# The mixture-of-experts stage of a two-layer kernel: how TensorE gets its 39 expert offsets into registers

## The chip, the cores and the metric

The kernel runs on one core of a Trainium2 chip. The metric is the device time of one execution of the whole program in microseconds (us). The core has five engines with an instruction stream each: TensorE (PE; its weight loads are listed as PEld), VectorE (DVE), ScalarE (ACT), GpSimd (POOL) and SyncE (SP). They run side by side and wait for one another by semaphores. Each has a sequencer that handles register instructions by itself; the trace lists those of TensorE as PEldq, and does not count them as busy time.

## The reference, cut to what matters

Two layers, each an attention part and a mixture of experts, over 2048 tokens of 128 numbers. The expert part picks, for each token, the 2 of 8 experts with the highest router score, and adds their two outputs with softmax weights:

```python
scores = jax.nn.softmax(xt @ Wg.T, axis=-1)
w, idx = jax.lax.top_k(scores, TOPK)                  # TOPK = 2 of E = 8
...
h = silu(einsum('td,ehd->teh', xt, W1)) * einsum('td,ehd->teh', xt, W3)
out = einsum('teh,edh->ted', h, W2)
y = einsum('te,ted->td', cw, out)                     # cw: the two weights of a token
```

The hidden width is 352 in the first layer and 256 in the second. The rest (a selective scan in the first layer, a linear attention in the second, layer norms and gates) is not touched by the change.

## The kernel before, in words

`build` runs the stages one after another, each in a block of its own whose end is a barrier of all engines: modulation, layer norm, the scan, layer norm, `moe("f0")`, then for the second layer layer norm, attention, layer norm and `moe("f1")`. The change is in `moe`, which is so built twice. The two copies share the names (the trace writes both as `..._f`), and differ in the width and in what is loaded beside them.

`moe` computes only the two experts that a token wants. The 4096 pairs of token and expert are sorted by expert and cut into NB = 39 blocks of 128 rows, each of one expert.

- TensorE turns the normalised tokens into rows (L304), ScalarE copies them out, and SP stores them in HBM as `h_rows` (L285).
- VectorE makes the plan (L453 to L520): the chosen experts, the place of each pair in the sorted list, and two tables. `which_i` (L513) holds for each of the 39 blocks the offset of its expert in the weight tensors, an integer of 4 bytes each, side by side in partition 0. `src` and `dest` (L520, L519) hold the row numbers for gathering and scattering. TensorE helps with 32 small matmuls (L317).
- TensorE waits for `which_i` and loads the 39 offsets into registers (L321 and L322, a Python loop that is written out). Its expert matmuls need them, since they address the weights with `ds(expert[b], width)`.
- GpSimd waits for `src` and gathers the rows of the first `AHEAD` = 6 blocks from HBM into the ring `xb` (L425). After that it does one scatter (L433) and one gather (L425) for each block, in this order: scatter b waits for block b's result `ob`, and gather b + 6 stands behind it.
- TensorE runs the blocks: `turn` transposes a gathered block (L329), `gate_up` makes the two hidden products (L336), `turn_hidden` transposes the hidden rows (L344), `down` makes the output (L353). The order is turn(0), turn(1), gate_up(0), and then for each i: turn(i + 2), gate_up(i + 1), turn_hidden(i), down(i - 1). Between them ScalarE (L394, L401) and VectorE (L535, L542, L547) take results out of PSUM.
- When all 39 blocks have been scattered, SP loads the rows back (`yb`, L292), and they are scaled, added and transposed onto `x` (L414, L563, L372, L567).

Of the kernel before, what the change touches and what calls it, by code (L numbers as in the profile page):

```python
# [16 lines left out]
P = 128  # L17
# [10 lines left out]
NE = 8  # L28
NB = 2 * T // P + NE - 1
# [11 lines left out]
def build(nc, a, out):  # L41
    top = ExitStack()
    with top:
        def sb(name, shape, dt=F32, on=top, **kw):
            return on.enter_context(nc.sbuf_tensor(name, shape, dt, **kw))
# [10 lines left out]
        def bank(b, n=1):  # L56
            return PS[:, b * CH:(b + n) * CH]
# [141 lines left out]
        def moe(tag, layer, width, den_eps, with_bias, gate_col, w1, w3, w2, weights_loaded, n_weights,  # L199
# [5 lines left out]
            with ctx:  # L205
                KC = -(-width // P)
# [14 lines left out]
                count = sb(f"count_{tag}", [P, 4, NE], on=ctx)  # L221
# [12 lines left out]
                which_i = sb(f"which_i_{tag}", [P, NB], I32, on=ctx)  # L234
# [46 lines left out]
                @block.sync  # L281
                def _(sp):
                    for c in range(NC):
                        sp.wait_ge(rows_ready, c + 1)
                        sp.dma_start(h_rows[c * CH:(c + 1) * CH].rearrange("(t p) d -> p t d", p=P),  # L285
                                     rows[:, c * TPC:(c + 1) * TPC, :]).then_inc(rows_stored, 16)
                    issue(sp, loads)
                    sp.wait_ge(scattered, 16 * NB)
                    for c in range(NC):
                        for k in range(2):  # L290
                            part = y_rows[k * T + c * CH:k * T + (c + 1) * CH]
                            sp.dma_start(yb[:, k, c * TPC:(c + 1) * TPC, :],  # L292
                                         part.rearrange("(t p) d -> p t d", p=P)).then_inc(y_loaded[c], 16)
                    if store is not None:
                        for c in range(NC):
                            tok = slice(c * CH, (c + 1) * CH)
                            sp.wait_ge(added, c + 1)
                            sp.dma_start(store[:, tok], x[:, tok]).then_inc(s_out, 16)
                        sp.wait_ge(s_out, 16 * NC)

                @block.tensor
                def _(pe):
                    for t in range(NT):
                        mm = pe.transpose(PS[:, ROWS_BANK * CH + t * P:ROWS_BANK * CH + (t + 1) * P],  # L304
                                          h[:, t * P:(t + 1) * P], ident[:])
                        if t % TPC == TPC - 1:
                            mm.then_inc(rows_psum, 1)
                    pe.wait_ge(both_ready, 1)
                    pe.matmul(bank(RANK_BANK)[:, 0:NE * NT], before_less_one[:], both[:].rearrange("p e t -> p (e t)"),
                              start=True, stop=True, skip_group_check=True)  # L310
                    pe.matmul(bank(RANK_BANK)[:, NE * NT:2 * NE * NT], ones_bf[:], both[:].rearrange("p e t -> p (e t)"),
                              start=True, stop=True, skip_group_check=True).then_inc(ranked, 1)
                    pe.wait_ge(val_ready, 2)
                    for k in range(NK):
                        if k % 8 == 0:
                            pe.wait_ge(row_known, k // 8 + 1)
                        mm = pe.matmul(bank(BACK_BANK)[:, 0:2 * NB], in_row[:, k, :],  # L317
                                       val[:, k].rearrange("p v b -> p (v b)"), start=(k == 0), stop=(k == NK - 1))
                    mm.then_inc(inverse_psum, 1)
                    pe.wait_ge(which_ready, 1)  # L320
                    expert = [pe.value_load(which_i[0:1, b:b + 1], min_val=0, max_val=(NE - 1) * KC * P)  # L321
                              for b in range(NB)]  # L322
                    pe.wait_ge(weights_loaded, n_weights)

                    def turn(b):
                        pe.wait_ge(gathered[b % RX], 16 * (b // RX + 1))
                        if b >= 1:
                            pe.wait_ge(xt_ready, b)
                        pe.transpose(bank(XT_BANK)[:, 0:P], xb[:, b % RX, :], ident[:]).then_inc(xt_psum, 1)  # L329

                    def gate_up(b):
                        pe.wait_ge(xt_ready, b + 1)
                        if b >= RH:
                            pe.wait_ge(hid_ready, b - RH + 1)
                        for j, (w, done) in enumerate(((w1, gate_ready), (w3, up_ready))):
                            pe.matmul(bank(GU_BANK + b % RH * 2 + j)[:, 0:width], xt[:, b % RT, :],  # L336
                                      w[:, ds(expert[b], width)], start=True, stop=True).then_inc(done, 1)

                    def turn_hidden(b):
                        pe.wait_ge(hid_ready, b + 1)  # L340
                        if b >= RH:
                            pe.wait_ge(hidt_ready, b - RH + 1)
                        for k in range(KC):
                            mm = pe.transpose(bank(HT_BANK + b % RH)[:, k * P:(k + 1) * P],  # L344
                                              hid[:, b % RH, k * P:(k + 1) * P], ident[:])
                        mm.then_inc(hidt_psum, 1)

                    def down(b):
                        pe.wait_ge(hidt_ready, b + 1)
                        if b >= 1:  # L350
                            pe.wait_ge(ob_ready, b)
                        for k in range(KC):
                            mm = pe.matmul(bank(OUT_BANK)[:, 0:P],  # L353
                                           hidt[:, b % RH, k * P:(k + 1) * P], w2[:, ds(expert[b] + k * P, P)],
                                           start=(k == 0), stop=(k == KC - 1))
                        mm.then_inc(down_ready, 1)

                    turn(0)
                    turn(1)
                    gate_up(0)  # L360
                    for i in range(NB + 1):
                        if i + 2 < NB:
                            turn(i + 2)
                        if i + 1 < NB:
                            gate_up(i + 1)
                        if i < NB:
                            turn_hidden(i)
                        if i >= 1:
                            down(i - 1)
                    for t in range(NT):  # L370
                        pe.wait_ge(z_ready, t + 1)
                        mm = pe.transpose(PS[:, t * P:(t + 1) * P], z[:, t % RT, :], ident[:])  # L372
                        mm.then_inc(zt_psum, 1)
# [1320 lines left out]
```

## Time and profile before

| | us |
|---|---|
| time, median of 3 runs | 856.81 (852.79 to 858.57) |
| time of the profiled execution | 852.95 |
| its span in the trace | 850.5 |

| engine | busy us | share of the span |
|---|---|---|
| TensorE, matmuls | 568.5 | 67% |
| TensorE, weight loads | 341.2 | 40% |
| VectorE | 533.3 | 63% |
| GpSimd | 474.2 | 56% |
| ScalarE | 341.3 | 40% |

No engine is busy all the time: the program is a chain of stages with different limits, so what a change in `moe` is worth is read from the stretches of `moe`, about 320 to 488 us for the first layer and 687 to 850 us for the second. In the rows below a start is in us from the start of the span. In brackets stand the idle time of that engine just before the instruction and what ended it; `<-issue` means that the engine waited for nothing that the profile shows as another engine's work, for instance its own sequencer.

### The profile page before, as it was taken

What the parts mean: (1) busy time and instruction counts of PE and PEld (TensorE: products, weight loads), DVE (VectorE), ACT (ScalarE), POOL (GpSimd) and SP (SyncE); (2) the same over time, 40 slices, a digit from 0 to 9 for tenths busy, and PEclk for the clock granted to TensorE, in tenths of its full rate; (3) what the DMA queues carried; (4) which work ended last, traced back from release to release, by engine and by line L of the source; (5) the groups of instructions that cost most, each with busy time, mean ns of one, the idle gap of its engine ahead of it and who ended that gap; (6) DMA issues with size and microseconds to landing.
All of it is one profiled execution on the core that took longest, in us unless ns stands there. A gap on an engine that the chain in (4) does not pass through costs nothing. (4 is left out here: it accounts for less than half of the span.)

```text
span 850.5 us, 8634 instructions
## 1 busy us (share of the span) xinstructions
PE 568.5 (67%) x2142; PEld 341.2 (40%) x2142; DVE 533.3 (63%) x875; ACT 341.3 (40%) x575; POOL 474.2 (56%) x371
## 2 busy tenths in 40 slices
PE   6770577766677864079999359996747651577772
PEld 3320122222222243057677237884234240466661
DVE  3666999999999737024344346998959362233333
ACT  5765543443434262023333264665213620122332
POOL 2154898998979910227676125774347002277771
PEclk9895789999999985579999688997978955699995
DMA  3000656443353166001111404000000010011115
GB/s 114 4 9 8 136 105 113 109 108 93 97 117 106 50 203 198 19 16 54 46 52 47 112 1 149 0 0 1 0 0 0 1 50 19 9 53 54 50 51 158
DMA packets 43974, 53.39 MB, mean 63 GB/s; under 512 B 6304, under 2 KB 28896, under 8 KB 43552
## 3 DMA queue, kind: packets, MB, share of 16 engines
q1 hardware_dynamic: 38944, 42.70, 19.1%
q0 software_dynamic: 4992, 10.23, 4.1%
q8 instruction: 18, 0.29, 0.1%
q14 instruction: 20, 0.16, 0.1%
HBM read 44.39 MB, written 8.52 MB: 62 GB/s over the span
## 5 line engine op out<-in xcount | busy, mean ns | idle before, releaser
L967 PE MATMUL PS<-prod,ident 128*128 128x512 f32 x256 | 135.0, 658 | 37.4 <-POOL prod L1032 33.0
L1032 POOL TENSOR_TENSOR prod<-st,cs 128x1024 f32<-128x1024 f32 x64 | 149.0, 2354 | 17.4 <-DVE st L1071 17.4
L1071 DVE TENSOR_TENSOR_SCAN st<-PS,st,db 128x512 f32<-128x512 f32 x128 | 155.5, 1265 | 0.0
L1003 ACT ACTIVATE PS<-delta,a_neg 128x512 f32<-128x512 f32 x128 | 88.1, 691 | 113.9 <-DVE st L1071 113.8
L433 POOL DMA_INDIRECT y_rows_f<-ob_f,dest_f x78 | 76.9, 986 | 81.3 <-DVE ob_f L547 62.7
L425 POOL DMA_INDIRECT xb_f<-h_rows_f,src_f x78 | 75.5, 968 | 61.9 <-DVE src_f L520 38.8
L336 PE MATMUL PS<-expert_w,xt_f 128*128 x312 | 102.4, 452 | 0.0
L394 ACT ACTIVATE sg_f<-PS 128x352 f32<-128x352 f32 (+1 forms) x78 | 33.1, 424 | 153.2 <-PE PS L336 153.2
L967 PEld LDWEIGHTS PS<-prod,ident 128*128 128x128 f32 x256 | 50.3, 206 | 98.4 <-POOL prod L1032 51.1
L542 DVE TENSOR_TENSOR hid_f<-sg_f,PS 128x352 f32<-128x352 f32 (+1 forms) x78 | 36.8, 472 | 71.3 <-PE PS L336 51.7
L329 PE MATMUL PS<-ident,xb_f 128*128 128x128 f32 x78 | 25.4, 325 | 77.0 <-issue 51.9
L535 DVE COPY xt_f<-PS 128x128 f32<-128x128 f32 x78 | 22.5, 289 | 74.7 <-PE PS L329 74.5
L336 PEld LDWEIGHTS PS<-expert_w,xt_f 128*128 128x128 f32 x312 | 55.3, 198 | 14.7 <-issue 1.8
L1348 POOL TENSOR_TENSOR half<-sq 128x512 f32<-128x512 f32 x32 | 41.2, 1290 | 31.0 <-ACT sq L1313 29.9
L353 PE MATMUL PS<-expert_w,hidt_f 128*128 x390 | 57.2, 278 | 1.6 <-DVE ob_f L547 1.6
L1057 DVE TENSOR_TENSOR db<-u,PS 128x1024 f32<-128x1024 f32 x44 | 52.6, 1196 | 1.3 <-PE PS L959 1.3
L353 PEld LDWEIGHTS PS<-expert_w,hidt_f 128*128 128x128 f32 x390 | 50.3, 194 | 2.3 <-issue 2.3
L959 PE MATMUL PS<-bc_split,sel 96*128 96x512 bf16 x44 | 19.0, 433 | 44.9 <-DVE db L1057 24.6
L1020 POOL TENSOR_TENSOR db<-u,bb 128x1024 f32<-128x1024 f32 x20 | 47.2, 2359 | 0.0
L329 PEld LDWEIGHTS PS<-ident,xb_f 128*128 128x128 f32 x78 | 11.3, 145 | 86.8 <-issue 54.1
L401 ACT ACTIVATE hidt_f<-PS 128x384 f32<-128x384 f32 (+1 forms) x78 | 34.1, 438 | 29.2 <-PE PS L344 29.2
L1313 ACT ACTIVATE sq<-PS 128x1024 f32<-128x1024 f32 x32 | 32.9, 1028 | 18.3 <-PE PS L65 18.2
(254 smaller groups left out, 1054.8 us busy)
## 6 DMA issues: line engine op xcount, KB each, us to landing
cs<-bc_rows SPq DMA_DIRECT2D x64, 256.0 KB, 3.5
bb<-bc_rows SPq DMA_DIRECT2D x20, 256.0 KB, 4.4
yb_f<-y_rows_f SPq DMA_DIRECT2D x16, 256.0 KB, 4.9
expert_w<-in_w SPq DMA_DIRECT2D x2, 1408.0 KB, 7.8
expert_w<-in_w SPq DMA_DIRECT2D x4, 512.0 KB, 10.1
h_rows_f<-rows_f SPq DMA_DIRECT2D x8, 256.0 KB, 2.5
expert_w<-in_w SPq DMA_DIRECT2D x2, 1024.0 KB, 6.6
xb_f<-h_rows_f,src_f POOLq DMA_INDIRECT x78, 2.5
```

The lines of the kernel that those rows point to most:

```text
L336: pe.matmul(bank(GU_BANK + b % RH * 2 + j)[:, 0:width], xt[:, b % RT, :], w[:, ds(expert[b], width)], start=True, stop=True).then_inc(done, 1)
L353: mm = pe.matmul(bank(OUT_BANK)[:, 0:P], hidt[:, b % RH, k * P:(k + 1) * P], w2[:, ds(expert[b] + k * P, P)], start=(k == 0), stop=(k == K ...
L425: pool.indirect_dma_start(xb[:, b % RX, :], None, h_rows, bass.IndirectOffsetOnAxis(ap=src[:, b:b + 1], axis=0)).then_inc(gathered[b % RX] ...
L433: pool.indirect_dma_start(y_rows, bass.IndirectOffsetOnAxis(ap=dest[:, b:b + 1], axis=0), ob[:, b, :], None).then_inc(scattered, 16)
L542: dve.tensor_tensor(hid[:, b % RH, 0:width], sg[:, b % RH, :], bank(GU_BANK + b % RH * 2 + 1)[:, 0:width], ALU.mult).then_inc(hid_ready, 1)
L967: mm = pe.matmul(bank(Y_BANK + j), ident[:], prod[:, n % RP, j, :], start=(n == 0), stop=(n == NS - 1))
L1003: act.activation(bank(DA_BANK + (n % RA) * HV + j), delta[:, j, c * CH:(c + 1) * CH], ACT.Exp, scale=a_neg[:, j, n:n + 1]).then_inc(da_rea ...
L1020: pool.tensor_tensor(db[:, n % RB], u[:, :, c * CH:(c + 1) * CH], bb[:, g % RBB, :].unsqueeze(1).broadcast_to([P, HV, CH]), ALU.mult).then ...
L1032: pool.tensor_tensor(prod[:, n % RP], st[:, n], cs[:, n % RC, :].unsqueeze(1).broadcast_to([P, HV, CH]), ALU.mult).then_inc(prod_ready, 1)
L1057: dve.tensor_tensor(db[:, n % RB], u[:, :, c * CH:(c + 1) * CH], bank(B_BANK).unsqueeze(1).broadcast_to([P, HV, CH]), ALU.mult).then_inc(d ...
L1071: dve.tensor_tensor_scan(st[:, n, j, :], bank(DA_BANK + (n % RA) * HV + j), db[:, n % RB, j, :], initial=st[:, n, j, CH - 1:CH], op0=ALU.m ...
L1348: pool.tensor_tensor(half[:, s], sq[:, s, :, 0:DH // 2], sq[:, s, :, DH // 2:DH], ALU.add).then_inc(half_ready[s], 1)
```

## The change

Before, `value_load` is called once for each block. Each call gives one `TENSOR_LOAD` of one register, and two register instructions that check at run time that the value is within 0 and the highest offset. Now three calls load 13 neighbouring offsets each, into 13 registers each, and there is no check at run time: a reason is given instead, that the value is already the least of a count and NE - 1, times KC * P. Nothing else differs but line numbers, which are higher by 4 behind this place; the instruction lists of the other four engines are the same.

```diff
@@ -318,8 +318,12 @@
                     mm.then_inc(inverse_psum, 1)
                     pe.wait_ge(which_ready, 1)
-                    expert = [pe.value_load(which_i[0:1, b:b + 1], min_val=0, max_val=(NE - 1) * KC * P)
-                              for b in range(NB)]
+                    expert = []
+                    for b in range(0, NB, NB // 3):
+                        expert += nc.values_load_multi_w_load_instructions(
+                            which_i[0:1, b:b + NB // 3], engines=[mybir.EngineType.PE], min_val=0,
+                            max_val=(NE - 1) * KC * P,
+                            skip_runtime_bounds_check_because="the least of a count and NE - 1, times KC * P")[1]
                     pe.wait_ge(weights_loaded, n_weights)
```

TensorE's instructions in the first layer's expert stage before, from the last matmuls of the plan (L317) to the first expert matmul (L336). `TENSOR_LOAD` reads `which_i`, `ISA x2` are the two instructions of the check, and this pair of rows stands there 39 times (left out after the first two):

```order
L317 MATMUL PS<-val_f,in_row_f 128x78 x32
L321 TENSOR_LOAD which_i_f
L321 ISA x2
L321 TENSOR_LOAD which_i_f
L321 ISA x2
...
L329 MATMUL PS<-ident,xb_f 128x128 x2
L336 ISA
L336 MATMUL PS<-expert_w,xt_f 128x352
```

The same place now:

```order
L317 MATMUL PS<-val_f,in_row_f 128x78 x32
L323 TENSOR_LOAD which_i_f x3
L333 MATMUL PS<-ident,xb_f 128x128 x2
L340 ISA
L340 MATMUL PS<-expert_w,xt_f 128x352
```

117 instructions have become 3, between the same neighbours; the second layer's stage has the same difference.

## Rows read from the trace of the kernel before

**Rows 1.** The page: the chain that ended last, by engine.

```profile
POOL 8%; issue 5%; DVE 2%; PE 2%; DMA 1%; SPq 0%; ACT 0%; POOLq 0%; DVEq 0%
```

**Rows 2.** First layer, 340 to 376 us, in time: start, duration, engine, line, operation.

```profile
339.84 0.18 DVE L513 TENSOR_SCALAR which_i_f<-which_f 128x39 int32<-128x39 f32 x1
...
341.33 1.14 POOL L425 DMA_INDIRECT xb_f<-h_rows_f,src_f  x1 [19.40 <-DVE src_f L520]
...
342.77 0.95 POOL L425 DMA_INDIRECT xb_f<-h_rows_f,src_f  x1 [0.30 <-issue]
...
347.76 0.94 POOL L425 DMA_INDIRECT xb_f<-h_rows_f,src_f  x1 [0.30 <-issue]
365.63 0.18 PEld L329 LDWEIGHTS PS<-ident,xb_f 128*128 128x128 f32 x1 [26.16 <-issue]
...
366.62 0.18 PEld L329 LDWEIGHTS PS<-ident,xb_f 128*128 128x128 f32 x1 [0.81 <-issue]
...
369.49 2.00 PE L336 MATMUL PS<-expert_w,xt_f 128*128 x4
...
371.66 0.27 PE L329 MATMUL PS<-ident,xb_f 128*128 128x128 f32 x1
...
374.73 1.00 POOL L433 DMA_INDIRECT y_rows_f<-ob_f,dest_f  x1 [26.02 <-DVE ob_f L547]
```

**Rows 3.** L321 in the first layer: count, min/median/max ns, first and last start.

```profile
L321 PEldq TENSOR_LOAD <-which_i_f x39: 293/301/492, 340.1 to 364.9; - x39
L321 PEldq FUSED_REGOPS  x39: 146/146/168, 340.6 to 365.3; - x39
L321 PEldq SEQ_ASSERT  x39: 18/18/28, 340.8 to 365.5; - x39
```

**Rows 4.** The same in the second layer.

```profile
L321 PEldq TENSOR_LOAD <-which_i_f x39: 293/301/309, 705.7 to 730.5; - x39
```

**Rows 5.** Gather 0's time to landing, of the first layer (L425 alone, 341 to 342 us).

```profile
DMA to landing us min/median/max: 2.7/2.7/2.7
```

**Rows 6.** Second layer, 700 to 745 us, the chain that ended last, in time.

```profile
706.98 2.54 DMA xb_f<-h_rows_f,src_f
709.52 21.75 issue
731.27 0.46 PE PS L329
...
738.74 0.99 POOL y_rows_f L433
```

**Rows 7.** Second layer, the same stretch in the timeline.

```profile
708.31 0.96 POOL L425 DMA_INDIRECT xb_f<-h_rows_f,src_f  x1 [0.30 <-issue]
...
731.24 0.18 PEld L329 LDWEIGHTS PS<-ident,xb_f 128*128 128x128 f32 x1 [26.10 <-issue]
...
732.24 0.18 PEld L329 LDWEIGHTS PS<-ident,xb_f 128*128 128x128 f32 x1 [0.81 <-issue]
```

**Rows 8.** First layer, steady blocks in the timeline: GpSimd's pair, and `down` (L353) twice.

```profile
376.04 0.97 POOL L425 DMA_INDIRECT xb_f<-h_rows_f,src_f  x1 [0.31 <-issue]
377.31 1.00 POOL L433 DMA_INDIRECT y_rows_f<-ob_f,dest_f  x1 [0.30 <-issue]
...
419.65 0.83 PE L353 MATMUL PS<-expert_w,hidt_f 128*128 x6
...
420.43 1.35 PE L336 MATMUL PS<-expert_w,xt_f 128*128 x4
...
421.94 0.83 PE L353 MATMUL PS<-expert_w,hidt_f 128*128 x6
```

**Rows 9.** Stretches: length, busy us (instructions) of each engine, TensorE's granted clock, DMA share, GB/s.

```profile
320.00:340.00 20.00, 7.74 (x55) 6.30 (x54) 16.75 (x40) 4.44 (x9) 0.77 (x2) 0.50 0.70 211
340.00:366.00 26.00, 0.34 (x1) 0.18 (x1) 1.86 (x11) 1.40 (x2) 5.86 (x6) 0.50 0.06 15
366.00:376.00 10.00, 9.45 (x40) 6.56 (x40) 3.54 (x10) 3.06 (x7) 1.00 (x1) 0.76 0.01 2
376.00:472.00 96.00, 91.17 (x508) 69.42 (x506) 37.49 (x108) 34.20 (x72) 68.59 (x71) 0.98 0.17 49
```

## The prediction, made before the changed kernel was timed

> **What bounds the kernel now.** I read the page first. Its chain of work that ended last is spread over many lines, with GpSimd's gathers and scatters ahead and "issue" second [rows 1]. Issue is time in which an engine waits for nothing that another engine does, so I looked for where TensorE has it. The timeline of the first expert stage shows it at once: the plan's table `which_i` is written at 339.84 for 0.18 us, and TensorE's next work is the weight load of turn(0) at 365.63, after 26.16 us of idleness that ended by "issue" [rows 2]. The rows of the line with the offset loads fill exactly this hole. 39 loads start between 340.1 and 364.9, and the last check starts at 365.5 and takes 18 ns, so it is over at 365.52, 0.11 us before the weight load [rows 3]. One offset costs (364.9 - 340.1) / 38 = 0.653 us: 0.301 for the load, 0.146 and 0.018 for the check, and 0.188 in the three gaps between them. The second layer is the same: loads from 705.7 to 730.5, and turn(0) at 731.24 [rows 4, 7].
>
> Everybody else waits behind that. GpSimd has issued its six gathers by 347.76 + 0.94 = 348.70, and then idles 26.02 us until it can scatter block 0 at 374.73 [rows 2]. From there GpSimd sets the pace of the stage. Its gather at 376.04 and its scatter at 377.31, each with 0.30 us behind it, show 1.27 + 1.30 = 2.57 us for a block (377.31 + 1.00 + 0.30 - 376.04), while TensorE does one in 421.94 - 419.65 = 2.29 us [rows 8]. So the stage ends when GpSimd's chain ends, and that chain starts with scatter 0, which starts a fixed time after TensorE's start: 374.73 - 365.63 = 9.10 us in the first layer, 738.74 - 731.24 = 7.50 in the second [rows 2, 6, 7]. What is taken off TensorE's start comes off the end of the stage, one for one, and the stages stand one behind another, with a barrier in between.
>
> **The change, part by part.** *The checks go.* 39 x (0.146 + 0.018) us, and their gaps. *39 loads become 3.* Their fixed costs go 36 times; what remains is the cost of a register beyond the first in one load, r, and this no row shows, since every load of this program fills one register. Three loads take, at r = 0: 0.49 for the first (the 492 ns of the longest row, taken to be the first, as it starts at 340.1 and the first check at 340.6), 2 x 0.30, and three gaps of 0.188 / 3 = 0.06, together 1.3 us in the first layer. In the second none is over 0.309, which gives 3 x 0.30 + 0.19 = 1.1 us [rows 3, 4]. To this 36 r is added.
>
> *What is late next.* turn(0) also needs gather 0. It is issued at 341.33 and lands 2.7 us later, at 344.0 [rows 2, 5]; in the second layer at 706.98 + 2.54 = 709.52 [rows 6]. With 0.1 us to the weight load, TensorE can start at 344.1 and 709.6 at the earliest. turn(1), which stands ahead of gate_up(0), starts 366.62 - 365.63 = 0.99 us after turn(0). Gather 1, at 342.77 and 708.31 plus the same 2.54 us, has landed at 345.3 and 710.8 [rows 2, 6, 7], so it would hold turn(1) up by 0.2 us in each layer. The later gathers come every (347.76 - 342.77) / 4 = 1.25 us, less than a block of TensorE. So at most 365.6 - 344.1 - 0.2 = 21.3 and 731.2 - 709.6 - 0.2 = 21.4 us are to be had, 42.7 in all. This holds while the loads are over by 344.0, 3.9 us after their start: 1.3 + 36 r = 3.9 gives r = 0.072 us.
>
> *The bound from above.* One whole load, with everything that it does around the read, is 0.301 us, so r = 0.301 is the dear end. The loads then take 1.3 + 10.8 = 12.1 and 1.1 + 10.8 = 11.9 us, TensorE starts at 340.1 + 12.1 + 0.1 = 352.3 and 705.7 + 11.9 + 0.1 = 717.7, and the gain is 13.3 + 13.5 = 26.8 us. The cheap end is r = 0.
>
> Which value? A sequencer instruction that reads nothing takes between 0.018 and 0.146 us here, so most of a load's 0.301 us is the read itself [rows 3]. If thirteen reads are made one by one, r is close to 0.3 less a fixed part; if they are made in one go, r is near nothing. I take the middle of the two ends, r = 0.15. The loads then take 6.7 and 6.5 us, TensorE starts at 346.9 and 712.3, and the gains are 18.7 and 18.9 us, **37.6 us** in all.
>
> The Trainium skill speaks against the idea that one load makes many registers cheap. Its page "Runtime: NRT & Kernel Launch", section "Instruction fetch mechanics", gives about 200 ns a register for such a load "even for bulk". That is said of registers loaded from HBM, while `which_i` lies in SBUF; by its figure, as an estimate, three loads take 39 x 0.2 = 7.8 us, and the gain is about 36 us. Its page "DMA: Bandwidth & Descriptors", section "Latency and other measured facts", instead gives a `tensor_load` a floor of some 600 ns that is made up for by doing several at once. The trace's 0.301 us is half of that floor; by it three loads are 1.8 us, and all 42.7 us come off.
>
> *What could lose its cover.* Between 340 and 366 us TensorE does nothing else, and GpSimd's six gathers lie beside the loads; they still run as before. TensorE's clock does not change by this: its granted clock is 0.50, which is 1.2 GHz, in the 20 us before the loads and during them, 0.76 in the 10 us behind and 0.98, near 2.4 GHz, later [rows 9]. So turn(0) starts at the low level with the loads or without them, and the first transpose at the high one comes at 371.66, 6.0 us after the start [rows 2]; the 9.10 us to scatter 0 hold this ramp already. Scatter 0 comes at the earliest at 344.1 + 9.1 + 0.2 = 353.4, and GpSimd is free at 348.70, so that it doesn't wait for the gathers.
>
> *The sum.* 852.95 us of the profiled execution less 37.6 is 815.4. That execution was one of the quick ones, 3.9 us under the median; from the median 856.81 the same gain leads to 819.2. I say **817 us**.
>
> **The rivals.**
>
> *All hidden (35 in 100).* r is under 0.072 us, and gather 0 ends the wait in both layers. For it: the gaps and the handling of 39 instructions are gone whatever a register costs. Against it: the read is most of a load [rows 3]. Time: 852.95 - 42.7 = 810.3, or 814.1 from the median.
>
> *Each register at nearly its old price (13 in 100).* r is from 0.25 to 0.30. For it: if every register is a read of its own that must come back before the next, only the fixed part falls away. Time at 0.301: 852.95 - 26.8 = 826.2, or 830.0 from the median. Between these two lies the forecast with r from 0.072 to 0.25 (45 in 100); at 0.25 the gain is 26.8 + 36 x 0.05 x 2 = 30.4, so its own range goes from 810.3 to 822.6, or 826.4 from the median.
>
> *The clock stays low (3 in 100).* TensorE is now idle for about 5 us where it was for 26, and its clock could rise at another point of the block loop. At the low level a gate_up is 2.00 us against 1.35 in quick blocks [rows 2, 8], so that a block is about 2.29 x 2.00 / 1.35 = 3.4 us by this estimate, and TensorE would set the pace and not GpSimd. A clock that rises 20 us later costs about 6 blocks x (3.4 - 2.57) = 5 us a layer. The gain would fall to 28 us, 825. Against it: both stretches ahead are at 0.50 as it is [rows 9].
>
> *Slower (2 in 100).* A load of 13 registers is dearer than 13 loads of one with their checks. The place is the same hole, and the point from which it decides is 25.4 us for the three loads, r = (25.4 - 1.3) / 36 = 0.67 us, over twice the price of a whole load. At r = 0.9 the loads take 33.7 us, and the kernel 852.95 + 2 x 8.3 = 869.6. Nothing in the trace speaks for it.
>
> *No change (2 in 100).* The wait goes on under another name, for instance for weights, or TensorE's code arrives only at 365 us. The rows of the loads fill the hole to 0.1 us [rows 3], which leaves little for it. Time: 853 to 857.
>
> **How the numbers follow.** The range goes from 809, all hidden against the quickest run before (852.8 - 42.7 = 810.1, and a microsecond for the run's own spread), to 830, the dear end from the median. It leaves out the last two rivals and some of the spread between runs. About 1%, 8.5 us, is what a measurement of this kernel can tell from no change. A gain under 8.5 us needs r over 0.55 us. So: faster 0.96, same 0.02, slower 0.02.
>
> **What would show it.** The loads' rows: 3 in each layer, by the forecast about 2.1 us long each (12 x 0.15 + 0.3); under 1.2 us each the first rival holds, from 3.3 us on the second. TensorE's wait ahead of turn(0) in the first layer falls from 26.2 us to about 7.4; if it ends by the gather and not by "issue", the loads are hidden. Scatter 0 comes 9.1 and 7.5 us after turn(0), and block follows block on GpSimd in 2.57 us. Granted clocks of the block loop stay near 1. The forecast is wrong if the loads' rows are short and the stage still ends less than 18 us earlier, since then the pace of GpSimd or the clock has taken it back.

## The result, and the profile after

| | before | changed |
|---|---|---|
| median, us | 855.35 (852.79 to 858.57, 4 runs) | 821.54 (816.63 to 825.95, 4 runs) |
| time of the profiled execution | 852.95 | 816.63 |
| its span | 850.5 | 814.8 |

The ratio is 0.960, with a 95% interval of 0.953 to 0.967: faster by 34 us, where 37.6 were forecast, and inside the range of 809 to 830. The two profiled executions are 36.3 us apart.

TensorE's wait is shorter. The first layer's stage in the timeline of the changed kernel, lines higher by 4 than before; it answers to [rows 2]:

```profile
339.22 0.18 DVE L517 TENSOR_SCALAR which_i_f<-which_f 128x39 int32<-128x39 f32 x1
...
347.22 0.18 PEld L333 LDWEIGHTS PS<-ident,xb_f 128*128 128x128 f32 x1 [8.36 <-issue]
...
351.07 2.35 PE L340 MATMUL PS<-expert_w,xt_f 128*128 x4
...
356.65 1.01 POOL L437 DMA_INDIRECT y_rows_f<-ob_f,dest_f  x1 [8.56 <-DVE ob_f L551]
```

The idle time ahead of turn(0) is 8.36 us where it was 26.16, and still ends by "issue" and not by the gather. The sequencer's rows say what fills it. They are the line of the loads in the changed kernel, first in the stretch in which only the first load starts, then in that of the other two (it answers to [rows 3]):

```profile
L323 PEldq TENSOR_LOAD <-which_i_f x1: 1301/1301/1301, 339.4 to 339.4; - x1
L323 PEldq TENSOR_LOAD <-which_i_f x2: 3102/3107/3112, 340.8 to 344.0; - x2
```

Three loads of 13 registers each, and they don't cost the same: 1.3 us, then 3.1 and 3.1. Together, from 339.4 to 347.1, they take 7.7 us. The second layer has 1.11, 3.1 and 3.1. Its part of the chain that ended last answers to [rows 6]:

```profile
686.05 2.54 DMA xb_f<-h_rows_f,src_f
688.59 3.81 issue
692.41 0.46 PE PS L333
...
700.19 0.99 POOL y_rows_f L437
```

Gather 0 lands at 688.59, and the loads hold TensorE for another 3.8 us, where it was 21.75.

To see where the 36 us came from, I split each expert stage of the two profiles at the write of `which_i`, the weight load of turn(0), the first scatter and the last:

| us | first layer, before | changed | second layer, before | changed |
|---|---|---|---|---|
| `which_i` to turn(0) | 25.79 | 8.00 | 25.73 | 7.80 |
| turn(0) to scatter 0 | 9.10 | 9.43 | 7.50 | 7.81 |
| scatter 0 to the last scatter | 97.11 | 94.37 | 92.61 | 95.21 |
| sum | 132.00 | 111.80 | 125.84 | 110.82 |

(The last scatters start at 471.84 and 831.35 before, at 451.02 and 795.40 in the changed kernel.) TensorE's start gave 17.8 + 17.9 = 35.7 us. The stages became 20.2 + 15.0 = 35.2 us shorter; the other 1.1 us between the two profiles lie outside the expert stages. So the sum agrees with a gain that is passed on one for one, and neither layer does: the first got 2.4 us more and the second 2.9 us less. In the third line of the table the first layer gains 2.7 us and the second loses 2.6; the second line takes 0.3 us from each. What differs in the third line are waits in GpSimd's chain. Before, in the first layer:

```profile
413.89 0.33 PE L329 MATMUL PS<-ident,xb_f 128*128 128x128 f32 x1 [1.90 <-DMA xb_f<-h_rows_f,src_f]
...
416.18 1.49 PE L353 MATMUL PS<-expert_w,hidt_f 128*128 x6
...
418.28 0.98 POOL L433 DMA_INDIRECT y_rows_f<-ob_f,dest_f  x1 [2.78 <-DVE ob_f L547]
```

The gather that TensorE waits for here was issued at 409.4, on GpSimd's regular beat, and this is its time to landing (it was 2.7 us for gather 0 in [rows 5], and the median of the gathers around it is 2.5):

```profile
DMA to landing us min/median/max: 4.4/4.4/4.4
```

The same in the changed kernel's second layer, with the landing time of the gather issued at 748.5 and, last, the stretch behind the wait (columns as in [rows 9]):

```profile
752.74 0.47 PE L333 MATMUL PS<-ident,xb_f 128*128 128x128 f32 x1 [2.33 <-DMA xb_f<-h_rows_f,src_f]
753.00 1.99 PE L340 MATMUL PS<-expert_w,xt_f 128*128 x4
...
756.08 1.03 PE L340 MATMUL PS<-expert_w,xt_f 128*128 x4
...
756.74 0.98 POOL L437 DMA_INDIRECT y_rows_f<-ob_f,dest_f  x1 [2.14 <-DVE ob_f L551]
```

```profile
DMA to landing us min/median/max: 4.2/4.2/4.2
752.70:755.50 2.80, 2.76 (x9) 2.29 (x10) 0.70 (x2) 0.43 (x2) 1.60 (x2) 0.50 0.24 66
```

The same thing in both: one gather lands 1.7 to 1.9 us later than the others. TensorE has used up its lead and waits about 2 us for it, and the matmuls behind the wait run at about half speed (1.49 us for `down` against 0.83 in [rows 8], and a `gate_up` of 1.99 against 1.03 in the next block), at a granted clock of 0.50 in the second case, where it was 1.00 in the 5 us before the wait. Block results come late, and GpSimd, which sets the pace, waits 2 to 3 us for them. Where it happens changes from run to run: apart from the last scatters of a stage, GpSimd has no such wait in the second layer before, and in the changed kernel none in the first layer, where no gather took over 2.6 us, and two in the second (1.13 and 2.14 us of waiting). Why single gathers land late is not shown. The changed kernel's four times spread over 9 us.

### The profile page after: what moved, and what is told of

It reads as the page before. It is cut to its first block and busy times, and to the rows that moved or that the text cites. A ratio compares the mean times of both kernels' runs of the same rounds, so it can differ in the third digit from the quotient of the medians.

```text
span 814.8 us, 8406 instructions
## 1 busy us (share of the span) xinstructions
PE 570.1 (70%) x2142; PEld 342.4 (42%) x2142; DVE 533.3 (65%) x875; ACT 341.1 (42%) x575; POOL 474.1 (58%) x371
## 5 line engine op out<-in xcount | busy, mean ns | idle before, releaser
L340 PE MATMUL PS<-expert_w,xt_f 128*128 x312 | 104.5, 460 | 0.0
L340 PEld LDWEIGHTS PS<-expert_w,xt_f 128*128 128x128 f32 x312 | 56.1, 200 | 15.1 <-issue 1.6
L551 DVE COPY ob_f<-PS 128x128 f32<-128x128 f32 x78 | 22.7, 291 | 27.3 <-PE PS L357 27.2
```

## The experiments

Each is a small edit of the changed kernel, but where another is named. In the diffs a call is cut to its sizes. Ratios are to the kernel before, run on the same chip.

### The checks alone: 39 loads of one register, unchecked

```diff
-for b in range(0, NB, NB // 3):                  # 3 loads of NB // 3 = 13
+for b, n in [(k, 1) for k in range(NB)]:         # 39 loads of 1
```

> The 39 offsets are loaded by 39 instructions of one register, without the check. This is the removal of the checks alone. If a single load keeps its 0.301 us and the gap behind it its 0.06 us, the loads take 39 x 0.36 = 14.1 us a layer: TensorE's wait ahead of turn(0) falls from 26.2 to about 14.8 us, and the kernel is 2 x 11.3 = 22.6 us quicker than before (ratio about 0.974). The merging into three loads is then worth the remaining 2 x 6.5 us. If instead most of a load's 0.301 us is hidden behind something once the checks are gone, the loads come faster than 0.30 us apart, and merging is worth less.

Measured: 829.52 us, ratio 0.974 (0.968 to 0.979). The first layer's loads:

```profile
L323 PEldq TENSOR_LOAD <-which_i_f x39: 294/302/493, 341.2 to 355.3; - x39
```

A single load keeps its 0.302 us, and they follow each other every (355.3 - 341.2) / 38 = 0.371 us, against 0.653 with the check. So a check costs 0.28 us with its gaps, 11 us a layer, and turn(0) comes 355.73 - 341.01 = 14.7 us after `which_i`. Of the 17.8 us that TensorE's start gained, 11 are the checks' and 6.7 the merging's.

### The merging alone: three loads, each value checked

```diff
-    ..., skip_runtime_bounds_check_because="the least of a count and NE - 1, times KC * P")[1]
+    ...)[1]
```

> The changed kernel's three loads of 13, with the check of each value at run time kept: the merging alone, where single was the removal of the checks alone. If the checks cost here what they cost between single loads, (25.4 - 14.5) / 39 = 0.28 us each with their gaps, the loads and checks take 7.6 + 39 x 0.28 = 18.5 us: turn(0) comes 19 us after which_i is written, 11 us later than in the changed kernel, and the time is 2 x 11 us above it, a ratio of about 0.985 to the kernel before. If 78 register instructions in a row run closer together than between loads, at their bare 0.164 us a pair, it is 7.6 + 6.4 = 14.0 us, and the ratio about 0.975.

Measured: 839.72 us, ratio 0.984 (0.978 to 0.989). First layer:

```profile
L323 PEldq FUSED_REGOPS  x39: 146/146/168, 340.7 to 358.0; - x39
L323 PEldq SEQ_ASSERT  x39: 18/18/28, 340.9 to 358.2; - x39
L323 PEldq TENSOR_LOAD <-which_i_f x3: 1302/3107/3113, 339.3 to 351.4; - x3
```

turn(0) comes 358.32 - 339.09 = 19.2 us after `which_i`, as the first figure expected. The two parts of the change add up: with the checks the merging gives 25.8 - 19.2 = 6.6 us, and without them 14.7 - 8.0 = 6.7.

### No loads: a constant offset

```diff
-expert = [] ... nc.values_load_multi_w_load_instructions(...)
+expert = [0] * NB
```

> No loads at all: every block uses the weights of expert 0, by a constant offset, so that the output is not that of the reference. This is the bound of all that the loads cost. If gather 0 is what is late next, as the prediction says, turn(0) starts 4.2 us after which_i is written in either layer, and the kernel is 42.7 us quicker than before (ratio about 0.950), 7 us quicker than the changed kernel. If something else holds TensorE there, turn(0) comes later than the landing of gather 0. The block loop also loses its register arithmetic for addresses, which may make TensorE's blocks shorter, but GpSimd sets their pace at 2.57 us.

Measured: 811.78 us, ratio 0.952 (0.947 to 0.957). Timeline of the first layer:

```profile
340.00 0.18 DVE L512 TENSOR_SCALAR which_i_f<-which_f 128x39 int32<-128x39 f32 x1
...
341.48 1.14 POOL L424 DMA_INDIRECT xb_f<-h_rows_f,src_f  x1 [19.38 <-DVE src_f L519]
...
344.22 0.18 PEld L328 LDWEIGHTS PS<-ident,xb_f 128*128 128x128 f32 x1 [4.59 <-issue]
344.25 0.45 PE L328 MATMUL PS<-ident,xb_f 128*128 128x128 f32 x1 [4.44 <-DMA xb_f<-h_rows_f,src_f]
...
345.43 0.18 PEld L328 LDWEIGHTS PS<-ident,xb_f 128*128 128x128 f32 x1 [1.03 <-DMA xb_f<-h_rows_f,src_f]
```

turn(0) is 4.2 us after `which_i` and 2.7 us after gather 0's issue, the landing time in [rows 5]. Its weight load's row still says "issue", though there is nothing to load any more; the row of its matmul names the gather, where the same row of the changed kernel says `[8.21 <-issue]`. turn(1) waits for gather 1. Gather 0 is what is late next, as forecast, and all the loads together are worth about 5% of the kernel.

### Where the loads start: 16, 16 and 7 registers, and 13 of them shifted by one

```diff
-for b in range(0, NB, NB // 3):
+for b, n in [(0, 16), (16, 16), (32, 7)]:        # sixteens
...
+for b, n in [(1, 13), (14, 13), (27, 13)]:       # shifted; which_i one wider, values from column 1
```

> Three loads again, but of 16, 16 and 7 registers, so that all three start at a multiple of 64 bytes from the start of which_i, where the changed kernel's second and third start at 52 and 104 bytes. Theory A, alignment: a load that starts at a multiple of 16 (or 32) bytes costs about 0.1 us a register, as the changed kernel's first (1.1 to 1.3 us for 13), and any other 0.24. Then the three take about 1.5 + 1.4 + 0.7 = 3.6 us, gather 0 ends the wait, and the kernel is at the bound, 42 us quicker than before (ratio about 0.951). Theory B, the first load is quick because it is the first (something is buffered), and the later ones are slow wherever they start: 1.5 + 3.8 + 1.7 = 7.0 us, half a microsecond from the changed kernel's 7.6, and the same time as it within noise (ratio 0.96).

> As the changed kernel, three loads of 13, but which_i is one element wider and the offsets stand from its second element on, so that the loads start at 4, 56 and 108 bytes from its start. Theory A, alignment: no load starts at a multiple of 16 bytes, so all three take 3.1 us, 9.5 us in all, and turn(0) is 1.9 us later than in the changed kernel in either layer. Theory B, the first is quick since it is the first: 1.2 + 3.1 + 3.1 us as in the changed kernel, and the same time.

The loads' rows of the first layer, of 16, 16 and 7 registers:

```profile
L323 PEldq TENSOR_LOAD <-which_i_f x3: 1082/1113/1286, 339.7 to 342.2; - x3
```

and of the shifted ones:

```profile
L323 PEldq TENSOR_LOAD <-which_i_f x3: 3109/3112/3284, 339.8 to 346.3; - x3
```

Alignment, not order. With aligned starts the second load of 16 is as quick as the first, and a misaligned first load of 13 takes 3.28 us. The time with 16, 16 and 7 is 812.87 us (ratio 0.955, 0.949 to 0.960), within 1.1 us of the kernel without loads. Its turn(0) is 343.80 - 339.49 = 4.3 us after `which_i`. With the shift turn(0) is 10.0 us after it (349.53 - 339.55), 2.0 us later than in the changed kernel, as theory A expected; the kernel was timed once, at 819.96 us, inside the changed kernel's own spread, which is too wide to show the 3.8 us expected of two layers.

### What a load costs: six sizes in one kernel

```diff
-for b in range(0, NB, NB // 3):
+for b, n in [(0, 3), (3, 5), (8, 4), (12, 13), (25, 7), (32, 7)]:
```

The kernel was timed once, at 818.15 us; it is read for its rows. Each row is one load of the second layer, by its start, in the order of the list:

```profile
L323 PEldq TENSOR_LOAD <-which_i_f x1: 782/782/782, 689.3 to 689.3; - x1
L323 PEldq TENSOR_LOAD <-which_i_f x1: 1246/1246/1246, 690.1 to 690.1; - x1
L323 PEldq TENSOR_LOAD <-which_i_f x1: 339/339/339, 691.4 to 691.4; - x1
L323 PEldq TENSOR_LOAD <-which_i_f x1: 1114/1114/1114, 691.8 to 691.8; - x1
L323 PEldq TENSOR_LOAD <-which_i_f x1: 1707/1707/1707, 693.0 to 693.0; - x1
L323 PEldq TENSOR_LOAD <-which_i_f x1: 1066/1066/1066, 694.8 to 694.8; - x1
```

The misaligned loads are as expected (5 for 1.25, 7 for 1.71 us), and 48 bytes, a multiple of 16 and not of 32, is aligned enough. But "about 1.1 us whatever its count" falls: four registers take 0.34 us. So does a price that simply grows with the count (0.5 us for the 3 and 0.7 for the 4), since the 3 take longer than the 4, 0.78 us. Another law fits all the rows to within 0.1 us: a load costs about 0.1 us and 0.24 us for each read, where the loads that start at a multiple of 16 bytes read four neighbouring values at a time, and what is left over one by one, and all other loads read one value at a time. The "reads" are a way to count that fits the times; no row shows them one by one.

| registers, at byte | reads | by the law, us | measured, us |
|---|---|---|---|
| 3 at 0 | 3 | 0.82 | 0.78 |
| 5 at 12 | 5 | 1.30 | 1.25 |
| 4 at 32 | 1 | 0.34 | 0.34 |
| 13 at 48 | 3 + 1 | 1.06 | 1.11 |
| 7 at 100 | 7 | 1.78 | 1.71 |
| 7 at 128 | 1 + 3 | 1.06 | 1.07 |

(The 5 at byte 12 pass a multiple of 16 after one value and still cost five reads: what counts is where the load starts. Misaligned loads of 13, by the law 3.22 us, take 3.11.) The law was then put to a load it hadn't seen, with the last experiment.

### The changed kernel and the aligned loads side by side, and two gathers more ahead

```diff
-RX, RT, RH, AHEAD = 8, 4, 2, 6
+RX, RT, RH, AHEAD = 8, 4, 2, 8                   # ahead8: beside loads of 16, 16 and 7
```

> The changed kernel itself once more, to stand beside the next two on one chip. Its four times so far spread from 816.6 to 826.0 us. The loads' rows should again be about 1.3, 3.1 and 3.1 us long, and turn(0) 8.0 us after which_i is written. If the spread comes from how often a late gather makes TensorE idle and its clock fall to 0.5, the block loops of its profile show those waits, and the time again varies by several us with the loads unchanged.

> The version with loads of 16, 16 and 7 registers, beside the changed kernel on one chip. By theory A each layer's turn(0) comes 3.8 us sooner than in the changed kernel, so the kernel is 7.6 us quicker: a ratio to the kernel before of 0.952, where the changed kernel has 0.960. If the clock's dips in the block loop decide instead, the two are the same.

> As the version with loads of 16, 16 and 7 registers, and AHEAD is 8 in place of 6, as many as the ring xb has places. By the theory that GpSimd's chain from scatter 0 on sets the end of the stage, two gathers of 1.27 us in either layer move from this chain into the time in which GpSimd waits for block 0 (about 5 us), which gives 2 x 2 x 1.27 = 5.1 us: ratio 0.946 to the kernel before. The rival: TensorE's blocks and the tail set the end, since the last blocks already wait for TensorE and not for GpSimd; then the gain is under 2 us.

| | us | ratio, 95% interval |
|---|---|---|
| the changed kernel again | 819.03 | 0.961 (0.957 to 0.964) |
| loads of 16, 16 and 7 | 812.65 | 0.952 (0.949 to 0.956) |
| the same with AHEAD 8 | 801.74 | 0.940 (0.937 to 0.944) |

The aligned loads beat the changed kernel by 6.4 us where 7.6 was expected; the intervals don't overlap. In its second profile the changed kernel has the loads and the start of turn(0) that were expected (1.30, 3.10 and 3.11 us, and 8.0 us after `which_i`), and again waits in the block loops. This execution took 822.49 us, 5.9 us more than the first profiled one, and its two expert stages, from `which_i` to the last scatter, took 113.1 and 111.7 us, only 2.2 us more in sum: most of this difference is in other stages. AHEAD 8 gave 10.9 us more, twice the expected 5.1. Both rows are TensorE's waits for gathers (in total, times, longest) in the first layer's stage, with 6 ahead and with 8; the longest is in both the wait for gather 0, ahead of turn(0), so the others fall from 7.4 to 0.9 us:

```profile
PE PS L332 <- DMA xb_f<-h_rows_f,src_f: 11.8, 7, 4.4
```

```profile
PE PS L332 <- DMA xb_f<-h_rows_f,src_f: 5.4, 3, 4.5
```

and these GpSimd's waits for block results there, again with 6 and with 8:

```profile
POOL y_rows_f L436 <- DVE ob_f L550: 15.1, 11, 4.8
```

```profile
POOL y_rows_f L436 <- DVE ob_f L550: 5.1, 7, 2.6
```

From `which_i` to the last scatter the first layer took 112.0 us with 6 ahead and 103.1 with 8, the second 105.7 and 100.9: 13.7 us less, of which other stages of these two profiles took 3 back. In the first layer 2.5 us are the two gathers that left the chain. The rest is waits: without its longest entry, which is the wait for block 0, the row of GpSimd's falls from 15.1 - 4.8 = 10.3 us in 10 waits to 5.1 - 2.6 = 2.5 us in 6, and 0.3 us of each wait is the gap that GpSimd has ahead of nearly every instruction. The two gathers more are also a cover for late landings, and the estimate had only counted their own time. The second layer shows it. With 6 ahead, single gathers of 3.8 us (changed kernel) and 3.9 us (16, 16 and 7) made GpSimd wait 1.13 and 1.42 us for a block result. With 8 ahead a gather of 3.8 us still made TensorE wait 1.96 us, but GpSimd had no wait for a block result behind block 0 that was over 0.4 us.

### AHEAD 8 in the kernel before

```diff
 # the kernel before, its 39 checked loads as they were
-RX, RT, RH, AHEAD = 8, 4, 2, 6
+RX, RT, RH, AHEAD = 8, 4, 2, 8
```

> The kernel before, with AHEAD 8 in place of 6 and the offset loads as they were. It tells whether what AHEAD gave (11 us instead of the 5 expected) needs the quick loads. If two gathers a layer leave GpSimd's chain and late gathers no longer hold TensorE up, the gain is the same here, 5 to 11 us: ratio 0.987 to 0.994. If it came from something that the quick loads had made tight, there is none here: ratio 1.00.

Measured: 843.31 us, ratio 0.987 (0.983 to 0.992), 10 us quicker, at the upper end of what was expected. The gain doesn't need the quick loads. It is a second, independent weakness of the block loop, and the change neither made it nor fixed it.

### A fortieth column

```diff
 # from the kernel with AHEAD 8
+pool.memset(which_i[:, NB:], 0).then_inc(padded, 1)      # which_i has NB + 1 columns; VectorE waits for it too
-for b, n in [(0, 16), (16, 16), (32, 7)]:
+for b, n in [(0, 16), (16, 16), (32, 8)]:
```

> As the version with AHEAD 8, and the table which_i has a 40th column of zero, so that the loads are of 16, 16 and 8 registers. By the law that the runs so far suggest, a load costs about 0.1 us and 0.24 us for each read, and a read takes four neighbouring values where the address is a multiple of 16 bytes and one value otherwise. The three loads then make 4, 4 and 2 reads and take 1.1 + 1.1 + 0.6 us, where the load of 7 took 1.1 (one read of four, three of one). The time stays as it was, 0.94 of the kernel before, since gather 0 ends the wait: the loads were already over 0.4 us ahead of it. If TensorE starts sooner than gather 0 lands, the theory of what is late next is wrong.

Measured: 799.66 us, ratio 0.937 (0.932 to 0.942), with loads of

```profile
L323 PEldq TENSOR_LOAD <-which_i_f x3: 599/1112/1289, 340.6 to 343.1; - x3
```

Eight registers cost 0.60 us where seven cost 1.06 to 1.08, as the law says. turn(0) is at 344.60, 4.3 us after `which_i` at 340.33, as without any load, so TensorE doesn't start ahead of gather 0; the time is that of AHEAD 8 within the intervals.

## Why the prediction was right, and where it was not

**The bound, and what is late next: right.** The 26 us were the sequencer's loads and checks, and the kernel without loads starts TensorE when gather 0 lands. The forecast of 42.7 us for "all hidden" is 42.6 us there (854.35 - 811.78).

**The loads' size: close, by luck in the averaging.** The step took one price r for every register beyond the first, 0.15 us, halfway between the ends, and expected loads of about 2.1 us each. By the measured 7.7 and 7.4 us in all, r is (7.7 - 1.3) / 36 and (7.4 - 1.1) / 36, about 0.18 us in either layer, within the forecast's 0.072 to 0.25. TensorE's start gained 17.8 and 17.9 us, 0.9 and 1.0 under the forecast. But no load costs 2.1 us. There is no single r: it is 0.24 us for a register that is read by itself and a quarter of it for one that is read in a group of four, and the changed kernel has one aligned load and two misaligned ones. Each of the first two rivals was near the truth for some of the loads. The aligned one takes 1.11 us in the second layer, under the 1.2 us that the first rival named (1.30 in the first layer, where the first load is 0.19 us longer). The misaligned ones take 3.1 us, a little under the 3.3 that the second named, with r = (3.11 - 0.30) / 12 = 0.23. So with other cuts of the same 39 values the same step would have missed: it gives 6.7 us for any three loads, and 16, 16 and 7 took 3.6 us, the shifted ones 9.6.

In sum the trace has 7.7 and 7.4 us for 39 registers; a register cost 0.24 us misaligned and 0.07 us aligned (1.1 us for 16). The page "Runtime: NRT & Kernel Launch" of the Trainium skill, section "Instruction fetch mechanics", gives about 200 ns a register even for bulk, said of registers loaded from HBM; 39 of them would take 7.8 us, as an estimate. The trace agrees with that sum alone, and with no single load. (The gain that the prediction's own working gives for 7.8 us is 35.2 us, not 36.) One register took 0.30 us and four aligned ones 0.34. The page "DMA: Bandwidth & Descriptors" of the Trainium skill, section "Latency and other measured facts", has a floor of about 600 ns for a `tensor_load`; the trace does not agree, and the measurement decides.

**"Comes off the end of the stage, one for one": wrong by layer, right in sum, with luck.** The step said that GpSimd's chain, once begun, runs at 2.57 us a block and so ends a fixed time after TensorE's start. It overlooked that TensorE, at 2.29 us a block, uses up the lead of six gathers; a gather that then lands late (4.2 and 4.4 us in place of 2.5) makes it wait, its granted clock falls, and the delay goes back to GpSimd. The kernel before had such a wait of 2.78 us in the trace, on the engine that the prediction called the pace. In the first layer the last scatters also wait for TensorE (0.89, 1.71 and 1.22 us in the changed kernel), so that its end goes by TensorE's blocks. The layers differ from one for one by +2.4 and -2.9 us in these profiles, which cancel to -0.5; that is luck. In the eight other profiles with 6 ahead, each against the one of the kernel before, the same difference goes from -3.1 us (16, 16 and 7, second profile) to +1.5 (the single loads), so in sum the step was good to about 3 us. The spread of the changed kernel's times, 9 us, is of the size of a few such waits. For them as its cause speaks that every kernel with 8 ahead spreads over at most 2.6 us (4 or 5 runs each), and those with 6 ahead over 3.5 to 10.6 (4 to 11 runs each); against it, that most of the 5.9 us between the changed kernel's two profiles is outside the expert stages. It stays open. AHEAD 8, which gave twice what the gathers themselves cost, shows what the step left out.

**The clock's ramp: right but for 0.3 us.** The granted clock is 0.50 in the stretch of the loads and 0.71 in the ten us behind (it was 0.50 and 0.76 in [rows 9]); columns as there:

```profile
339.30:347.20 7.90, 0.00 (x0) 0.00 (x0) 1.95 (x11) 1.48 (x2) 4.97 (x6) 0.50 0.12 33
347.20:357.20 10.00, 9.40 (x34) 6.18 (x35) 3.04 (x9) 2.79 (x6) 1.44 (x2) 0.71 0.05 13
357.20:455.00 97.80, 92.24 (x514) 69.69 (x512) 38.25 (x108) 34.40 (x73) 69.85 (x72) 0.99 0.17 50
```

The second gate_up takes 2.35 us where it was 2.00, and scatter 0 comes 9.43 us after turn(0) in place of 9.10, 7.81 in place of 7.50. The rival of a clock that stays low did not come: the block loop of the first layer has 0.99. The stretch at 0.50 behind a late gather, in the second layer, stands in no step. The rivals "slower" and "no change" did not either, and single and checked show why: every part of the change shortens the same hole by itself.

## What to carry to other kernels

Idle time that ends by "issue" can be the engine's own sequencer: look at its register instructions, and at the rows of both weight load and matmul, since the weight load's said "issue" here even where the gather held it. Then price a run-time check (0.28 us here) and a register load (0.37 us with its gap) as work on the path. Cut the loads so that each starts at a multiple of 16 bytes and takes a multiple of four values, and stop when they are shorter than the transfer that is late next. When one engine's chain sets the pace, look in the trace for its waits as well, and fill its idle time ahead of the chain (here with two gathers more) before counting on the pace.

## What was not expected of the hardware

A load of several registers costs as if it read four values at once or one at a time, by its start address: 16 registers in 1.11 us at a multiple of 16 bytes, 13 in 3.11 us elsewhere. Gathers of the same size land in 2.5 us, and single ones in up to 4.4. And TensorE's matmuls after a wait of about 2 us for such a gather ran at half speed (a `gate_up` of 1.99 against 1.03 us, at a granted clock of 0.50), so that a transfer which is late can cost the stage more than its delay: the one that was 1.9 us late held GpSimd for 2.78 us in place of its usual 0.30, the one 1.7 us late for 2.14.
